# Layer 0's first weights split once instead of folded per batch, its products run over two batches, and the kernel written out without loops

## The chip, the cores and the metric

The kernel runs on one core of a Trainium2 chip. The metric is device microseconds of one execution. The kernel before took 238.53 us (median of 3 runs, 236.06 to 241.9).

## The reference, cut to what matters

For 8 batches of 256 tokens by 256 features, two layers with residuals:

```
# layer 0; A, B: common and expert factors stacked, 32 rows, the expert chosen per batch
h  = relu(x @ wi.T + 2 * (x @ A1.T) @ B1)          # 256 -> 1024
x1 = x + h @ wo.T + 2 * (h @ A2.T) @ B2            # 1024 -> 256
# layer 1; the last 64 of 256 outputs by an expert chosen per batch
g   = gelu(x1 @ fc1.T + b1)                        # 256 -> 1024
out = x1 + concat(g @ fc2.T, g @ expert.T) + bias
```

## The kernel before

All products run in fp32r, and each operand is split into a rounded part `_hi` and the rest `_lo`. `products` (L231 to L233) makes three matmuls of each: hi by hi, hi by lo, lo by hi. The rounding is ACT's, the subtraction that makes `_lo` is DVE's (`lo_w` L542, `lo_h` L547, `lo_g` L553, `lo_x1` L568) or POOL's (factors L521, x L526, expert columns L710, fc1 and fc2).

Layer 0 goes batch by batch. The low-rank pair is folded into the base weight: `fold1` (L247, for wi) and `fold2` (L258, for wo) multiply the factors into the bank `ps_w` in four slices of 512 columns; for each slice DVE adds the base weight (`sum_w`, L537), ACT rounds (`round_w`, L383), DVE subtracts (`lo_w`). `unit_a` (4 per batch, two banks `ps_a`) makes x by wi with 256 columns a matmul; ACT's `relu` (L388) and DVE's `lo_h` empty the bank. `unit_b` adds h by wo into `ps_b`; `sum_x1` adds x. Layer 1 goes by pairs of batches, 512 columns a matmul, one pair behind: `unit_c` (fc1), `gelu`, `lo_g`, `unit_d` (fc2: one product over 512 columns, then two of 256 for the columns that hold the experts).

The order is written out by hand in `step`, 16 places to a pair: every place has a piece of layer 0 for this pair and a piece of layer 1 for the pair before. Pair 0 stands alone, pairs 1 and 2 are a loop, pair 3 and a last layer 1 close it. Engines run their own instructions strictly in order and meet at semaphores. Loads lie on SP's queue, except the first x and wi, which ACT starts. Before its data come, PE runs 31 matmuls on zeros (L354).

Of the kernel before, what the change touches and what calls it, by code (L numbers as in the profile page):

```python
# [18 lines left out]
FACW = F + D  # L40
F2W = D + P
GROUPS = P // RANK
WARM_UP = 31
FIRST = D + FJ * P


def program(nc, x, experts_in, factors, wi, wo, fc1, fc2, bias1, bias2, idx, out):
# [4 lines left out]
    with ExitStack() as ctx:  # L52
# [9 lines left out]
        def f(ap):  # L62

            return ap.bitcast(f32)
# [3 lines left out]
        x_raw = sb("x_raw", [P, 2, DC * T])  # L68
        fac_raw = [sb(f"fac{n}_raw", [P, FACW]) for n in (1, 2)]
        wi_raw = sb("wi_raw", [P, NJ, DC * FJ * P])  # L70
        wo_raw = sb("wo_raw", [P, NJ, FJ * D])
        fc_raw = sb("fc_raw", [P, FC * D])
        expert_raw = sb("expert_raw", [P, 2, FC * PART + 1])
# [3 lines left out]
        x_hi, x_lo = (sb(f"x_{s}", [P, 2, DC * T], f32r) for s in ("hi", "lo"))  # L77
        fac = [sb(f"fac{n}", [P, FACW], f32r) for n in (1, 2)]
        w1_hi, w1_lo = (sb(f"w1_{s}", [P, NJ, DC * FJ * P], f32r) for s in ("hi", "lo"))
        w2_hi, w2_lo = (sb(f"w2_{s}", [P, NJ, FJ * D], f32r) for s in ("hi", "lo"))  # L80
        h_hi, h_lo = (sb(f"h_{s}", [P, NJ, FJ * T], f32r) for s in ("hi", "lo"))
# [3 lines left out]
        g_hi, g_lo = (sb(f"g_{s}", [P, FC, T2], f32r) for s in ("hi", "lo"))  # L85

        zero = sb("zero", [P, 512], mybir.dt.bfloat16)
        scratch = sb("scratch", [P, 1])
        w_sum = sb("w_sum", [P, 2, 512])
        g_full = sb("g_full", [P, 2, T2])  # L90
        x1 = sb("x1", [P, DC, T2])
        x1_bias = sb("x1_bias", [P, DC, T2])
# [39 lines left out]
        bias_added = sem("bias_added")  # L132
        out_made = sem("out_made")

        def expert_cols(t, v):
            return t[:, :, (1 + v) * P + PART:(2 + v) * P]

        block = ctx.enter_context(nc.Block())


        @block.sync
        def _(sp):
            def load_factors(n, row, first=False):

                skip = 0 if first else RANK // 2
                for g in range(GROUPS):
                    sp.dma_start(fac_raw[n][g * RANK + skip:(g + 1) * RANK, :],
                                 factors[bass.ds(row, 1), n, skip:RANK, :].rearrange("a r n -> (a r) n"))\
                        .then_inc(in_fac[n], 16)

            def load_x(b, u):
                sp.dma_start(x_raw[:, u, :], x[bass.ds(b, 1), :, :].rearrange("a p n -> (a p) n"))\
                    .then_inc(in_x[u], 16)

            def load_expert(p, u, row):
                sp.dma_start(expert_raw[:, u, :],
                             experts_in[bass.ds(row, 1), :, :].rearrange("a p n -> (a p) n"))\
                    .then_inc(in_expert, 16)

            def row0(b):  # L160
                return sp.value_load(idx_sb[0:1, bass.ds(b, 1)], min_val=0, max_val=factors.shape[0] - 1)

            def row1(b):
                return sp.value_load(idx_sb[0:1, bass.ds(b + B, 1)], min_val=0, max_val=experts_in.shape[0] - 1)

            def store(q):
                for c in range(DC):
                    sp.wait_ge(out_made, DC * q + c + 1)
                    sp.dma_start(out[bass.ds(q, 1), :, c * T2:(c + 1) * T2].rearrange("a p n -> (a p) n"),
                                 x1_bias[:, c, :]).then_inc(out_stored, 16)  # L170

            def step(p, block1=True, last=False):

                for u in range(2):
                    b = 2 * p + u
                    if not last:
                        row = row0(b + 2)

                        sp.wait_ge(fac_ready[0], 3 * (b + 2))
                        load_factors(0, row)  # L180
                    if u == 0 and block1:
                        rows = [row1(2 * p + v) for v in range(2)]

                        sp.wait_ge(expert_ready, 2 * p)
                        sp.wait_ge(bias_added, 2 * p)
                        for v in range(2):
                            load_expert(p, v, rows[v])
                    if not last:

                        sp.wait_ge(fac_ready[1], 3 * (b + 2))  # L190
                        load_factors(1, row)

                        sp.wait_ge(x1_summed, b + 1)
                        load_x(b + 2, u)
                    if u == 0 and not block1:

                        sp.wait_ge(fc1_ready, NJ)
                        sp.dma_start(fc_raw[:, 0:FC * SHARED], fc2).then_inc(in_fc2, 16)
                if block1:
                    store(p - 1)  # L200

            sp.dma_start(idx_sb[:, :], idx).then_inc(in_idx, 16)
            sp.wait_ge(in_idx, 16)
            row = row0(0)
            load_factors(0, row, first=True)
            load_factors(1, row, first=True)
            sp.dma_start(wo_raw[:, :, :], wo).then_inc(in_wo, 16)
            row = row0(1)
            sp.wait_ge(fac_ready[0], 3)
            load_factors(0, row)  # L210
            load_x(1, 1)
            sp.wait_ge(fac_ready[1], 3)
            load_factors(1, row)
            sp.dma_start(fc_raw[:, :], fc1).then_inc(in_fc1, 16)
            sp.dma_start(bias1_sb[:, :], bias1).then_inc(in_bias, 16)
            sp.dma_start(bias2_sb[:, :], bias2).then_inc(in_bias, 16)
            for u in range(2):
                load_expert(0, u, row1(u))
            step(0, block1=False)
            with sp.Fori(1, PAIRS - 1) as p:  # L220
                step(p)
            step(PAIRS - 1, last=True)
            store(PAIRS - 1)
            sp.wait_ge(out_stored, 32 * (PAIRS + 1))


        @block.tensor
        def _(pe):
            def products(acc, w, v, start, stop):

# [4 lines left out]
            def fold1(b, j, bank=None):  # L235

                if bank is ps_first[0]:
                    pe.wait_ge(first_ready, 3)
                elif j == 0 or bank is ps_first[1]:
                    pe.wait_ge(fac_ready[0], 3 * (b + 1))  # L240
                if bank is None:

                    bank = ps_w
                    pe.wait_ge(w_summed, 8 * b + j)
                v = slice(D + j * FJ * P, D + (j + 1) * FJ * P)
                for c in range(DC):
                    mm = pe.matmul(bank[:, c * FJ * P:(c + 1) * FJ * P], fac[0][:, c * P:(c + 1) * P],  # L247
                                   fac[0][:, v], start=True, stop=True)
                mm.then_inc(fold1_done, 1)

            def fold2(b, j):

                if j == 0:
                    pe.wait_ge(fac_ready[1], 3 * (b + 1))
                pe.wait_ge(w_summed, 8 * b + NJ + j)
                for i in range(FJ):
                    k = j * FJ + i
                    mm = pe.matmul(ps_w[:, i * D:(i + 1) * D], fac[1][:, D + k * P:D + (k + 1) * P],  # L258
                                   fac[1][:, 0:D], start=True, stop=True)
# [541 lines left out]
```

## Time and profile before

| | us |
|---|---|
| median of 3 runs | 238.53 |
| the profiled execution, span | 239.3 |
| PE busy in it | 217.6 (91%) |
| DVE busy | 182.1 (76%) |
| ACT busy | 135.7 (57%) |
| POOL busy | 97.0 (41%) |
| last matmul's start to the end of the span | 4.1 |

The profiled execution lies 0.8 us above the median of the runs. A matmul's record lasts longer than its place in the stream, so PE counts as busy without a gap where matmuls follow each other closely; the distance between two starts is what one costs.

### The profile page before, as it was taken

How to read it: one execution, taken by the hardware profiler on the slowest of the kernel's cores; microseconds unless marked ns; L12 is line 12 of the kernel's file. 1: busy time of each engine (PE TensorE's matmuls, PEld its weight loads, DVE VectorE, ACT ScalarE, POOL GpSimd, SP SyncE). 2: the span in 40 equal slices, each digit the busy share in tenths (PEclk: the TensorE clock that was granted, in tenths of full speed). 3: DMA queues.
4: the chain of work that ended last, by engine and by line, in shares of the span. 5: the costliest groups of instructions: out<-in, count | busy, mean ns of one | idle time of the engine just before them, and what ended most of it. 6: DMA issues, size and time to landing. Idle time of an engine off the chain costs nothing.

```text
span 239.3 us, 4123 instructions
## 1 busy us (share of the span) xinstructions
PE 217.6 (91%) x1407; PEld 195.3 (82%) x1407; DVE 182.1 (76%) x229; ACT 135.7 (57%) x217; POOL 97.0 (41%) x68
## 2 busy tenths in 40 slices
PE   8857686969798899999999999999999999999993
PEld 2346685968686799999999999999999999988893
DVE  0079869989899998769899987797999967056602
ACT  2066553836587697542598976513999743029600
POOL 0036728835399470735077706270677100004000
PEclk9967979779999999999999999999999999999999
DMA  6993831150301032112301121203200200010002
GB/s 184 228 253 61 279 85 55 61 170 3 84 16 43 15 96 58 46 46 58 129 3 55 52 90 44 55 14 87 85 1 3 88 3 0 0 70 20 0 0 89
DMA packets 6945, 16.33 MB, mean 68 GB/s; under 512 B 1810, under 2 KB 1810, under 8 KB 6674
## 3 DMA queue, kind: packets, MB, share of 16 engines
q1 hardware_dynamic: 6210, 14.83, 21.1%
q10 hardware_dynamic: 720, 1.31, 1.9%
q8 instruction: 8, 0.13, 0.2%
q14 instruction: 7, 0.06, 0.1%
HBM read 14.03 MB, written 2.10 MB: 67 GB/s over the span
## 4 chain that ended last, share of the span: by engine, by line
PE 68%; DVE 16%; issue 4%; DVEq 0%; ACT 0%
DVE w_lo L542 9%; PE ps_d L232 6%; PE ps_d L231 6%; PE ps_d L233 6%; PE ps_b L232 5%; PE ps_b L231 5%; PE ps_c L231 5%; PE ps_c L232 5%; PE ps_b L233 5%; PE ps_c L233 5%; PE ps_a L231 5%; DVE w_sum L537 5%; PE ps_a L232 5%; PE ps_a L233 5%; PE ps_w L247 3%
## 5 line engine op out<-in xcount | busy, mean ns | idle before, releaser
L521 POOL TENSOR_TENSOR fac<-fac_raw,fac 32x256 fp32r<-32x256 f32 (+1 forms) x42 | 61.3, 1460 | 62.0 <-ACT fac L371 57.9
L542 DVE TENSOR_TENSOR w_lo<-w_sum,w_hi 128x512 fp32r<-128x512 f32 x64 | 69.3, 1083 | 0.1
L383 ACT ACTIVATE w_hi<-w_sum 128x512 fp32r<-128x512 f32 x64 | 40.1, 627 | 40.0 <-DVE w_sum L537 40.0
L231 PE MATMUL ps_a<-x_hi,w_hi 128*128 128x256 f32 x128 | 38.1, 298 | 1.9 <-DVE h_lo L547 1.1
L232 PE MATMUL ps_a<-x_lo,w_hi 128*128 128x256 f32 x128 | 37.7, 294 | 0.0
L233 PE MATMUL ps_a<-x_hi,w_lo 128*128 128x256 f32 x128 | 37.6, 294 | 0.0
L232 PE MATMUL ps_b<-h_lo,w_hi 128*128 128x256 f32 x128 | 37.2, 291 | 0.0
L233 PE MATMUL ps_b<-h_hi,w_lo 128*128 128x256 f32 x128 | 37.2, 290 | 0.0
L231 PE MATMUL ps_b<-h_hi,w_hi 128*128 128x256 f32 x128 | 37.2, 290 | 0.0
L553 DVE TENSOR_TENSOR g_lo<-g_full,g_hi 128x512 fp32r<-128x512 f32 x32 | 30.7, 961 | 4.1 <-ACT g_hi L399 4.1
L388 ACT ACTIVATE h_hi<-ps_a 128x512 fp32r<-128x512 f32 x32 | 18.9, 592 | 21.2 <-PE ps_a L233 21.1
L232 PE MATMUL ps_d<-g_lo,fc_hi 128*128 128x256 f32 (+1 forms) x96 | 30.7, 320 | 0.0
L231 PE MATMUL ps_d<-g_hi,fc_hi 128*128 128x256 f32 (+1 forms) x96 | 30.6, 319 | 0.0
L233 PE MATMUL ps_d<-g_hi,fc_lo 128*128 128x256 f32 (+1 forms) x96 | 30.5, 317 | 0.0
L537 DVE SCALAR_TENSOR_TENSOR w_sum<-ps_w,wo_raw 128x512 f32<-128x512 f32 x32 | 22.0, 686 | 10.0 <-PE ps_w L258 9.0
L231 PEld LDWEIGHTS ps_a<-x_hi,w_hi 128*128 128x128 f32 x128 | 26.0, 203 | 2.8 <-issue 1.3
L233 PEld LDWEIGHTS ps_a<-x_hi,w_lo 128*128 128x128 f32 x128 | 26.0, 203 | 0.0
L232 PEld LDWEIGHTS ps_a<-x_lo,w_hi 128*128 128x128 f32 x128 | 26.0, 203 | 0.0
L231 PE MATMUL ps_c<-x_hi,fc_hi 128*128 128x512 f32 x64 | 25.3, 396 | 0.7 <-DVE x_lo L568 0.7
L537 DVE SCALAR_TENSOR_TENSOR w_sum<-ps_w,wi_raw 128x512 f32<-128x512 f32 x29 | 19.8, 684 | 7.7 <-PE ps_w L247 7.3
L233 PEld LDWEIGHTS ps_b<-h_hi,w_lo 128*128 128x128 f32 x128 | 25.6, 200 | 0.0
L232 PEld LDWEIGHTS ps_b<-h_lo,w_hi 128*128 128x128 f32 x128 | 25.5, 199 | 0.0
(56 smaller groups left out, 406.4 us busy)
## 6 DMA issues: line engine op xcount, KB each, us to landing
fac_raw<-factors_dram SPq DMA_DIRECT2D x56, 80.0 KB, 2.9
expert_raw<-experts_in_dram SPq DMA_DIRECT2D x8, 256.5 KB, 2.8
out_dram<-x_bias SPq DMA_DIRECT2D x8, 256.0 KB, 2.1
x_raw<-x_dram SPq DMA_DIRECT2D x7, 256.0 KB, 2.7
fac_raw<-factors_dram SPq DMA_DIRECT2D x8, 160.0 KB, 7.3
wi_raw<-wi_dram ACTq DMA_DIRECT2D x4, 256.0 KB, 5.7
wo_raw<-wo_dram SPq DMA_DIRECT2D x1, 1024.0 KB, 11.6
fc_raw<-fc_dram SPq DMA_DIRECT2D x1, 1024.0 KB, 5.0
```

Source lines behind the costliest of these rows:

```text
L231: pe.matmul(acc, w[0], v[0], start=start, stop=False, skip_group_check=True)
L232: pe.matmul(acc, w[0], v[1], start=False, stop=False, skip_group_check=True)
L233: return pe.matmul(acc, w[1], v[0], start=False, stop=stop, skip_group_check=True)
L247: mm = pe.matmul(bank[:, c * FJ * P:(c + 1) * FJ * P], fac[0][:, c * P:(c + 1) * P], fac[0][:, v], start=True, stop=True)
L383: act.activation(dst[:, j, :], w_sum[:, j % 2, :], ACT.Copy).then_inc(w_rounded, 1)
L388: act.activation(h_hi[:, j, :], ps_a[j % 2][:, :], ACT.Relu).then_inc(h_rounded, 1)
L521: eng.tensor_tensor(fac[n][rows, cols], fac_raw[n][rows, cols], f(fac[n][rows, cols]), ALU.subtract).then_inc(fac_ready[n], 1)
L537: dve.scalar_tensor_tensor(out=w_sum[:, j % 2, :], in0=bank[:, :], scalar=ALPHA, in1=raw[:, j, :], op0=ALU.mult, op1=ALU.add).then_inc(w_s ...
L542: dve.tensor_tensor(lo[:, j, :], w_sum[:, j % 2, :], f(hi[:, j, :]), ALU.subtract)\
L553: dve.tensor_tensor(g_lo[:, k, :], g_full[:, k % 2, :], f(g_hi[:, k, :]), ALU.subtract)\
```

## The change: what it does

- wi is rounded and split once, at the start (`round_wi`, `lo_wi`), and no longer folded. Its products run over a pair of batches, 512 columns each (`a_base`: 6 matmuls for one of 8 tiles).
- The low-rank term of the first matmul is computed apart: `unit_low` makes 8 matmuls of 256 columns a pair from x and the split A1, ACT and DVE split the result (`low`), and `a_experts` adds one matmul of 256 columns for each batch and tile into the same bank. wo is still folded per batch.
- Factors come as three tables: A1 (32 KB a batch), B1 repeated on four row groups (512 KB), and the pair for wo repeated on three (480 KB). POOL has no work left; its subtractions are DVE's.
- The gelu's split tiles are a ring of four. The order of every engine is written out for each pair, with no loop. In pair 0 all of layer 0's first product comes ahead of the second. In the last layer 1 the 512-column product of fc2 runs for all 8 tiles, then each half of the expert product with a bank of its own. The zero matmuls are 9.

```diff
+            def a_base(p, i):
...
+                elif i >= 2 or p:
+                    pe.wait_ge(h_ready, FC * p + i - 1)
...
+                for c in range(DC):
...
+                    pe.matmul(a_bank(p, i)[:, :], wi_hi[:, j, w], x_hi[:, c, :], start=c == 0, stop=False,
+                    pe.matmul(a_bank(p, i)[:, :], wi_hi[:, j, w], x_lo[:, c, :], start=False, stop=False,
+                    pe.matmul(a_bank(p, i)[:, :], wi_lo[:, j, w], x_hi[:, c, :], start=False, stop=False,
+            def a_experts(p, i):
+                if i == 0:
+                    pe.wait_ge(low_ready, p + 1)
+                for u in range(2):
+                    if i == 0:
+                        pe.wait_ge(b1_ready, 2 * p + u + 1)
+                    mm = pe.matmul(a_bank(p, i)[:, t], b1[:, u, i * P:(i + 1) * P], low[:, t], start=False,
+            def fold(b, j):
+                if j == 0:
+                    pe.wait_ge(f2_ready, b + 1)
+                if b or j:
+                    pe.wait_ge(w_summed, NJ * b + j)
# PE, pair 0
+            a_base(0, 0)
+            a_base(0, 1)
+            unit_low(0)
+            a_base(0, 2)
+            a_base(0, 3)
+            for i in range(4):
+                a_experts(0, i)
+            unit_a(0, 4)
+            unit_a(0, 5)
+            fold(0, 0)
+            unit_a(0, 6)
+            fold(0, 1)
+            unit_a(0, 7)
# PE, pair p
+                    unit_a(p, 0)
+                    unit_a(p, 1)
+                    unit_c(q, 0)
+                    unit_a(p, 2)
+                    fold(b, 0)
+                    unit_c(q, 1)
...
+                    unit_a(p, 5)
+                    fold(b, 3)
+                    unit_d(q, 0)
...
+                for j in range(NJ):
+                    unit_b(b, j)
+                    if p == 0 and j < 2:
+                        fold(b, 2 + j)
+                    if j:
+                        fold(b + 1, j - 1)
+                    if p and not (hold and j >= 2):
+                        unit_d(q, 4 + j)
+                for j in range(NJ):
+                    unit_b(b + 1, j)
+                    if j == 0:
+                        fold(b + 1, NJ - 1)
+                    if j == 2 and p + 1 < PAIRS:
+                        unit_low(p + 1)
+            q = PAIRS - 1
+            unit_d(q - 1, 6)
+            unit_d(q - 1, 7)
# ACT
+            def round_expert(q):
+                    act.wait_ge(d_done, DC * FC * q)
...
+                    round_f2(b)
+                    relu(p, 0)
...
+                    round_w(b, 1)
+                    if p == 1:
+                        round_fc2(0)
+                        round_fc2(1)
+                    gelu(q, 2)
# DVE, pair 0 (first part), pair p (second part, cut)
+            lo_h(0, 0)
+            lo_f2(0)
+            for i in range(1, 6):
+                lo_h(0, i)
...
+                    sum_w(b, 1)
+                    if p == 1:
+                        lo_fc2()
+                    lo_g(q, 2)
+                    lo_w(b, 1)
+                    lo_h(p, 4)
+                    sum_w(b, 2)
...
+                sum_w(b + 1, 2)
+                sum_x1(b)
...
+                lo_expert(p)
+                if more:
+                    lo_low(p + 1)
+                sum_x1(b + 1)
+                lo_x1(b + 1)
```

## Rows read from the trace of the kernel before

**Rows 1.** The page: PE's busy time; PE's granted clock in 40 slices.

```profile
PE 217.6 (91%) x1407; PEld 195.3 (82%) x1407; DVE 182.1 (76%) x229; ACT 135.7 (57%) x217; POOL 97.0 (41%) x68
...
PEclk9967979779999999999999999999999999999999
```

**Rows 2.** Windows: length, busy of PE, PEld, DVE, ACT, POOL, clock, DMA share, GB/s.

```profile
0.00:14.12 14.12, 9.75 (x32) 3.65 (x32) 1.59 (x5) 3.37 (x5) 0.28 (x5) 0.99 0.85 210
14.12:62.68 48.56, 37.60 (x233) 35.21 (x233) 43.79 (x53) 27.09 (x42) 28.35 (x19) 0.83 0.37 111
62.68:81.84 19.16, 16.62 (x100) 13.90 (x100) 18.36 (x19) 13.69 (x24) 14.58 (x8) 1.00 0.16 45
81.84:235.40 153.56, 153.56 (x1044) 142.52 (x1044) 117.54 (x154) 91.56 (x148) 53.83 (x37) 1.00 0.14 43
```

**Rows 3.** Waits of PE, 14.12 to 62.68 us: total, times, longest.

```profile
PE ps_w L247 <- DVE w_sum L537: 4.5, 3, 2.2
PE ps_w L258 <- DVE w_sum L537: 4.1, 3, 1.7
```

**Rows 4.** Timeline of PE: start, length; 48 matmuls of 512 columns, 6 of 256.

```profile
62.68 0.51 PE L258 MATMUL ps_w<-fac 128*128 128x256 f32 x2 [1.08 <-DVE w_sum L537]
...
213.18 0.40 PE L231 MATMUL ps_c<-x_hi,fc_hi 128*128 128x512 f32 x1
...
223.87 0.39 PE L233 MATMUL ps_c<-x_hi,fc_lo 128*128 128x512 f32 x1
...
234.62 0.28 PE L231 MATMUL ps_d<-g_hi,fc_hi 128*128 128x256 f32 x1
...
235.21 0.28 PE L233 MATMUL ps_d<-g_hi,fc_lo 128*128 128x256 f32 x1
```

**Rows 5.** DVE: groups by line: count, busy us, mean ns, idle before.

```profile
L542 DVE TENSOR_TENSOR w_lo<-w_sum,w_hi 128x512 fp32r<-128x512 f32 x64 | 69.3, 1083 | 0.1
L665 DVE TENSOR_TENSOR fac<-fac_raw,fac 64x768 fp32r<-64x768 f32 x1 | 0.9, 950 | 0.0
L661 DVE TENSOR_TENSOR fac<-fac_raw,fac 32x256 fp32r<-32x256 f32 x2 | 0.8, 418 | 11.7 <-ACT fac L371 11.6
```

**Rows 6.** Timeline of DVE around 82 us.

```profile
82.31 0.68 DVE L542 TENSOR_TENSOR w_lo<-w_sum,w_hi 128x512 fp32r<-128x512 f32 x1
82.91 0.68 DVE L553 TENSOR_TENSOR g_lo<-g_full,g_hi 128x512 fp32r<-128x512 f32 x1
```

**Rows 7.** ACT: groups by line.

```profile
L383 ACT ACTIVATE w_hi<-w_sum 128x512 fp32r<-128x512 f32 x64 | 40.1, 627 | 40.0 <-DVE w_sum L537 40.0
L371 ACT ACTIVATE fac<-fac_raw 128x1280 fp32r<-128x1280 f32 x15 | 18.9, 1258 | 0.0
```

**Rows 8.** Timeline of DVE, ACT and PE around 16 us.

```profile
15.03 0.69 DVE L537 SCALAR_TENSOR_TENSOR w_sum<-ps_w,wi_raw 128x512 f32<-128x512 f32 x1
...
15.75 0.63 ACT L383 ACTIVATE w_hi<-w_sum 128x512 fp32r<-128x512 f32 x1 [1.79 <-DVE w_sum L537]
...
16.50 0.68 DVE L542 TENSOR_TENSOR w_lo<-w_sum,w_hi 128x512 fp32r<-128x512 f32 x1
...
17.33 0.55 PE L231 MATMUL ps_a<-x_hi,w_hi 128*128 128x256 f32 x1 [0.69 <-DVE w_lo L542]
```

**Rows 9.** Window of all engines while the first loads run; GB/s last.

```profile
2.00:13.00 11.00, 8.93 (x30) 3.37 (x28) 0.26 (x1) 2.40 (x4) 0.00 (x0) 1.00 0.98 241
```

**Rows 10.** DMA issues: count, KB each, median us to landing.

```profile
wi_raw<-wi_dram ACTq DMA_DIRECT2D x4, 256.0 KB, 5.7
```

**Rows 11.** Timeline of the end, on DVE and SP's queue.

```profile
234.89 1.33 DVE L575 TENSOR_TENSOR x_bias<-ps_d,x_bias 128x512 f32<-128x512 f32 x2 [7.60 <-PE ps_d L233]
...
235.61 1.03 SPq L169 DMA_DIRECT2D out_dram<-x_bias  x2
```

**Rows 12.** Windows of PE alone around 51 us: busy us, granted clock.

```profile
48.00:51.40 3.40, 1.55 (x11) 1.00 0.74 256
51.40:54.80 3.40, 3.40 (x19) 0.50 0.10 25
```

More of the change, by code:

```diff
@@ L40, with program @@
 FACW = F + D
+K2 = 3 * RANK
 F2W = D + P
[L42 to L47, printed above, removed]
+RING = 4
+WARM_UP = 9
+def program(nc, x, a1_table, b1_table, f2_table, experts_in, wi, wo, fc1, fc2, bias1, bias2, idx, out):
     f32, f32r, i32 = mybir.dt.float32, mybir.dt.float32r, mybir.dt.int32
@@ L168, in store @@
                     sp.wait_ge(out_made, DC * q + c + 1)
[L169 to L200, printed above, removed]
@@ L222, in _ @@
-            step(PAIRS - 1, last=True)
+            for c in range(DC):
+                sp.wait_ge(in_x[c], 16)
+            load_x(1)
+            load_a1(1)
+            sp.wait_ge(wi_ready, NJ)
+            sp.dma_start(raw[:, :], fc1).then_inc(in_fc1, 16)
+            sp.wait_ge(b1_ready, 1)
+            load_b1(2)
+            sp.wait_ge(b1_ready, 2)
+            load_expert(0)
+            sp.wait_ge(f2_ready, 1)
+            load_f2(1)
+            sp.wait_ge(fc1_ready, NJ)
+            sp.dma_start(raw[:, 0:FC * SHARED], fc2).then_inc(in_fc2, 16)
@@ L352, in _, with unit_d @@
-            pe.wait_ge(zeroed, 1)
-            for _ in range(WARM_UP):
-                pe.matmul(ps_a[1][:, :], zero[:, 0:P], zero[:, :], start=True, stop=True)
-            for j in range(NJ):
-                fold1(0, j, ps_first[j])
-            step(0, block1=False, first=True)
-            with pe.Fori(1, PAIRS - 1) as p:
-                step(p)
-            step(PAIRS - 1, last=True)
-            step(PAIRS, block0=False)
+            def unit_d(q, k):
+                unit_d0(q, k)
+                unit_d1(q, k)
@@ new lines, in _ @@
+            pe.wait_ge(zeroed, 1)
+            moving = zero[:, :].unsqueeze(1).broadcast_to([P, 4, P])
+            for _ in range(WARM_UP):
+                pe.matmul(ps_a[1][:, :], zero[:, :], moving, start=True, stop=True)
+            a_base(0, 0)
[9 more added lines that the diff above has]
+            unit_a(0, 6)
@@ L364, in _ @@
+            q = PAIRS - 1
+            unit_d(q - 1, 6)
+            unit_d(q - 1, 7)
+            for k in range(FC):
+                unit_c(q, k)
+            for k in range(FC):
+                unit_d0(q, k)
+            pe.wait_ge(expert_ready, 2 * q + 2)
+            for v in range(2):
+                acc = (ps_d[1], ps_w)[v][:, 0:T]
+                for k in range(FC):
+                    mm = d1_products(q, k, v, acc, k == 0)
+                mm.then_inc(d_done, 1)
         @block.scalar
@@ new lines, in round_f2, with round_w @@
+            def round_f2(b):
+                act.wait_ge(in_f2, 16 * (b + 1))
+                if b:
+                    act.wait_ge(fold_done, NJ * b)
+                act.activation(f2[0:K2, :], f2_raw[0:K2, :], ACT.Copy).then_inc(f2_rounded, 1)
+            def round_w(b, j):
+                n = NJ * b + j
+                act.wait_ge(w_summed, n + 1)
+                if b:
+                    act.wait_ge(b_done, n - NJ + 1)
+                act.activation(w2_hi[:, j, :], w_sum[:, n % 2, :], ACT.Copy).then_inc(w_rounded, 1)
@@ L524, in split_x @@
-        def split_x(eng, b, u):
-            eng.wait_ge(x_rounded, b + 1)
-            eng.tensor_tensor(x_lo[:, u, :], x_raw[:, u, :], f(x_hi[:, u, :]), ALU.subtract)\
-                .then_inc(x_ready, 1)
+            round_x(0, 0)
+            round_wi(0)
+            round_x(0, 1)
+            round_wi(1)
+            round_a1(0)
+            round_wi(2)
+            round_wi(3)
+            round_b1(0)
+            round_low(0)
+            round_b1(1)
+            round_f2(0)
+            for i in range(6):
+                relu(0, i)
@@ L529, in _, with lo_x @@
+            act.wait_ge(in_bias, 32)
+            q = PAIRS - 1
+            for k in range(FC):
+                gelu(q, k)
         @block.vector
         def _(dve):
-            def sum_w(n, j, done, done_n, raw, bank=ps_w, first=False):
-                dve.wait_ge(done, done_n)
-                if not first or j >= 2:
+            def lo_x(p, c):
+                dve.wait_ge(x_rounded, DC * p + c + 1)
+                dve.tensor_tensor(x_lo[:, c, :], x_raw[:, p % 2, c, :], f(x_hi[:, c, :]), ALU.subtract)\
+                    .then_inc(x_ready, 1)
@@ new lines, in _ @@
+            dve.memset(zero[:, :], 0.0).then_inc(zeroed, 1)
+            lo_x(0, 0)
+            lo_wi(0)
+            lo_x(0, 1)
+            lo_wi(1)
+            lo_a1(0)
+            lo_wi(2)
+            lo_wi(3)
+            lo_b1(0)
+            lo_low(0)
+            lo_b1(1)
+            lo_h(0, 0)
+            lo_f2(0)
+            for i in range(1, 6):
+                lo_h(0, i)
+            sum_w(0, 0)
+            lo_h(0, 6)
+            lo_w(0, 0)
+            sum_w(0, 1)
+            lo_h(0, 7)
@@ new lines, in _ @@
+            lo_w(0, 1)
+            for p in range(PAIRS):
+                b = 2 * p
+                q = p - 1
+                more = p + 1 < PAIRS
+                if p:
+                    lo_f2(b)
+                    lo_h(p, 0)
+                    lo_h(p, 1)
+                    lo_g(q, 0)
+                    lo_h(p, 2)
+                    sum_w(b, 0)
+                    lo_g(q, 1)
+                    lo_w(b, 0)
+                    lo_h(p, 3)
+                    sum_w(b, 1)
+                    if p == 1:
+                        lo_fc2()
+                    lo_g(q, 2)
+                    lo_w(b, 1)
+                    lo_h(p, 4)
+                    sum_w(b, 2)
+                    lo_g(q, 3)
+                    lo_w(b, 2)
+                    lo_h(p, 5)
+                    sum_w(b, 3)
+                    lo_g(q, 4)
+                    lo_w(b, 3)
+                    lo_h(p, 6)
+                    lo_g(q, 5)
+                    lo_h(p, 7)
+                    lo_f2(b + 1)
+                    lo_g(q, 6)
+                    lo_g(q, 7)
+                else:
+                    sum_w(b, 2)
+                    lo_w(b, 2)
+                    sum_w(b, 3)
+                    lo_w(b, 3)
+                    lo_f2(b + 1)
+                if more:
+                    lo_b1(b + 2)
+                    lo_x(p + 1, 0)
+                sum_w(b + 1, 0)
+                if more:
+                    lo_x(p + 1, 1)
+                lo_w(b + 1, 0)
+                if more:
+                    lo_a1(p + 1)
+                if p == 0:
+                    lo_fc1(0)
+                    lo_fc1(1)
+                sum_w(b + 1, 1)
+                if p == 0:
+                    lo_fc1(2)
+                lo_w(b + 1, 1)
+                if p == 0:
+                    lo_fc1(3)
+                sum_w(b + 1, 2)
+                sum_x1(b)
+                lo_w(b + 1, 2)
+                sum_w(b + 1, 3)
+                lo_x1(b)
+                lo_w(b + 1, 3)
+                if p and more:
+                    make_out(q)
+                if more:
+                    lo_b1(b + 3)
+                lo_expert(p)
+                if more:
+                    lo_low(p + 1)
+                sum_x1(b + 1)
+                lo_x1(b + 1)
+                if p and not more:
+                    make_out(q)
@@ L749 @@
+            q = PAIRS - 1
+            for k in range(FC):
+                lo_g(q, k)
+            dve.wait_ge(d_done, DC * FC * q + FC)
+            out_first(q)
+            dve.wait_ge(d_done, DC * FC * q + FC + 1)
+            out_half(q, 0, ps_d[1][:, 0:T])
+            dve.wait_ge(d_done, DC * FC * q + FC + 2)
+            out_half(q, 1, ps_w[:, 0:T]).then_inc(out_made, 1)
 def kernel(**inputs):
```

844 lines of the change are left out of this document (414 added, 430 removed).

## The prediction

> **What bounds the kernel now.** I read the page first, then windows by stage, then what PE waits for, then the price of each kind of instruction. PE is busy 91% of the span [rows 1], but not evenly [rows 2]: until 14.12 us it has only the zero matmuls; from there to 62.68 us, where pair 1 begins [rows 4], it is busy 37.6 of 48.6 us at a mean clock of 0.83, while DVE is busy 43.8; to 81.84 us it has small gaps; then comes a stream of 153.6 us without a gap at full clock. So there are two regimes. In the first pair DVE and the way from one engine to the next bound the kernel: of PE's waits there 8.6 us end with DVE's `w_sum`, the fold's addition [rows 3]. Later PE's columns do, and DVE (117.5 of 153.6 us) and POOL are hidden: taking work from them there gives nothing by itself. The page's slices show the clock's falls in the first pair only [rows 1].
>
> **Prices.** 48 matmuls of 512 columns start 10.69 us apart from first to last, 0.23 each; of 256 columns five steps take 0.59, so 0.12 [rows 4]. Pairing batches therefore saves hardly anything: two of 256 cost 0.24, one of 512 costs 0.23. One subtraction of 512 columns on DVE averages 1.08 us [rows 5], but 0.68, with starts 0.60 apart, where POOL does not disturb it [rows 6]; with POOL idle I take 0.68 and 0.60 throughout. Per column 256 and 768 give 1.04 ns [rows 5], so 1024 columns 1.14 between starts and `lo_f2` (256 and 1024) 1.48. ACT: 0.63 for 512, 1.26 for 1280 [rows 7], 1.05 for 1024. Handing over costs 0.03 from DVE to ACT, 0.12 from ACT to DVE, 0.15 from DVE to PE [rows 8]; from PE I take 0.2, a matmul's record reaching past its place.
>
> The Trainium skill, "TensorE: Matmul & The Clock Gate", section "Back-to-back issue gap", gives 131 ns for a sustained matmul of 512 columns; by that the 192 new base matmuls would cost 19 us less and the sum below would be some 226 us. The trace disagrees: 0.23 for that width [rows 4].
>
> **What the change moves on PE.** A pair loses 16 fold matmuls and gains 16 expert and 8 low-rank ones of 256 columns; 96 of 256 become 48 of 512. That is +8 x 0.12 - 48 x 0.01, about +0.5 us a pair: nothing won in the stream. From the start of pair 1 on PE has: three times first product 8 x (6 x 0.23 + 2 x 0.12) = 13.0, second 96 x 0.12 = 11.5, fold 1.9; four times fc1 48 x 0.23 = 11.0 and fc2 24 x 0.23 + 48 x 0.12 = 11.3; two low-rank of 1.0. Sum **170.4 us**; before, 62.68 to 235.40 took 172.7 [rows 2].
>
> **The first pair.** The first x and wi are 1.57 MB on ACT's queue; A1 and twice B1 on SP's add 1.11, the first wo pair 0.49. At 241 GB/s from 2 us on [rows 9] B1 is in at 13.1 and the pair at 15.1. wi lands earlier (5.7 us after its issue [rows 10]); 24 base matmuls and the low-rank ones (6.5 us) run from about 7, beside these loads. `b1` of batch 1 is rounded and split by 15.5, then the expert matmuls end the tiles. But ACT's `round_f2` (15.1 to 16.3) lies ahead of the first `relu`, and `lo_f2` behind the first `lo_h`. Tiles 4 to 7 reuse two banks, each behind relu 0.6, `lo_h` 0.68, handing over and 1.62 of matmuls, and by the orders written out they end at 26. The first second-product unit waits for `lo_w` until 26.6, the next until 29.8. Fold 3 ends at 31.5, and then PE must wait for the whole round of batch 1's factors: 0.2 + `sum_w` 0.69 + `round_w` 0.63 + `round_f2` 1.26 + 0.12 + `lo_f2` 1.48 + 0.15, about 4.5 us, to 36. The next folds wait for sums that stand on DVE behind 1.14 of `b1`, x, A1 and the four fc1 parts, which were partly POOL's: fold 1 ends at 38.5, fold 2 at 43.2, x1 of batch 0 at 47.7. From there batch 1's second product with the low-rank unit (6.9 us) runs to **54.8**, where pair 1 starts. Added: half clock. In the old stage it averaged 0.83 [rows 2]; on 27 us of matmuls that is 5.6 us more, of which I put half, 3.0, on the path. Ends: 0 and 8 (all of it, and the start still cold). So pair 1 starts at **57.8**, 4.9 earlier than before. The ends of the whole stage are 43 (DVE's busy time alone, below) and 63.
>
> **New waits after it**, each an instruction in order ahead of the one that PE needs:
> - At a pair's border tile 2 needs `lo_h` of tile 0, behind `round_f2`, `relu` on ACT and `lo_f2`, `lo_h` on DVE: 2.85 us after `lo_x1`, of which fc1's tile covers 1.5. With 0.4 for x1 this is 1.7 a border for pairs 2 and 3, 0.7 for pair 1: **4.1**.
> - In pair 1 fc2 is split in the middle: ACT 1.4 + 0.6, then DVE 1.67 + 0.60 (1536 and 512 columns) stand between `sum_w` 1 and 2. Fold 3 needs `sum_w` 2; counted from tile 3 that comes at 9.8 where PE arrives at 6.6: **3.2**. POOL did the subtraction before, off the path.
> - In pair 3 nothing lies between the last fold and batch 7's second product, which waits for `sum_w` and `sum_x1`: 0.2 + 0.6 + 0.69 + 0.15 = **1.6**.
> - Before the last layer 1, `round_expert` waits for all of fc2 of pair 2, and `lo_expert` stands ahead of `sum_x1` and `lo_x1` of batch 7: 0.2 + 0.25 + 0.63 + 0.63 + 0.12 + 0.6 + 0.69 + 0.63 + 0.12 + 0.68 + 0.15: **4.7** with PE idle; queued behind it is all of fc1.
> Sum **13.6**, with 5 and 19 as ends. The end: one DVE operation of 256 columns instead of two in 1.33 us before the last store [rows 11], 0.3 less: **3.7** after the last matmul, from 4.0.
>
> DVE after the first pair: per pair 8 `lo_h`, 8 `lo_g`, 8 `sum_w`, 8 `lo_w` at 0.60, two `lo_f2`, two `b1`, and some 7 us of smaller ones make 32 of PE's 50 us; ACT 30. Both are covered by the stream; if they were not, PE would wait at the folds. SP's loads grow by 0.38 MB a batch; DMA's share in the stream is 0.14 [rows 2], so they hide there.
>
> **Sum:** 57.8 + 170.4 + 13.6 + 3.7 = 245.5 us, against 239.3 of the same execution. That execution lies 0.8 above the median of the runs; in medians I say 245, 2.7% slower.
>
> **Rivals.**
> - *The first pair is bound by DVE's busy time alone, and faster.* For: DVE was busy 90% of the old stage [rows 2]; half of `w_lo` and POOL's disturbance are gone. Its work is 32 operations at 0.60 for h and w (h 8, sums 8, w 8, fc1 4, x1 4), 2 `lo_f2`, 2 `b1` and 3.2 of smaller, 27.7 us; from 15.5 pair 1 would start at 43.2, and the total is 231. It needs PE, ACT and DVE each to run ahead; against it, only two banks, two `w_sum` buffers and one `ps_w` let them. Chance 0.17.
> - *The waits after the first pair hide, no change.* The stream before runs 153.6 us without a gap [rows 2], so such hand-written orders can cover. Then only the last 4.7 stay: 57.8 + 170.4 + 4.7 + 3.7 = 236.6. Against: each wait above is an order within one engine. Chance 0.27.
> - *The clock falls after the new waits, slower still.* After a stretch in which PE was busy 1.55 of 3.4 us, the clock was 0.50 for the next 3.4 [rows 12], which costs 1.7. Two to four such falls after waits of 1.7 to 4.7 us give 249 to 252. Against: the small gaps from 62.68 to 81.84 brought none. The Trainium skill, "TensorE: Matmul & The Clock Gate", section "HAM oscillation — how this bites in real kernels", speaks against this change: idle stretches between bursts of matmuls bring the half rate back each time. Chance 0.14.
>
> **Numbers.** My forecast has 0.42, of which 0.08 lies under 243.3. About 2% is what a measurement of this kernel tells from no change (233.8 to 243.3). Faster 0.17, from the first rival; same 0.27 + 0.08 = 0.35; slower 0.34 + 0.14 = 0.48. The likeliest case alone spans 241 to 250; to leave out no more than 2 in 10 the range takes in the second rival, most of the first and the third: 232 to 252.
>
> **What will show it.** Pair 1's first base matmul at 55 to 61 us; PE idle 4 to 5 us after the first pair's fold 3, and again before the last fc1; a wait at fold 3 of pair 1 on `w_sum`; base matmuls 0.23 apart. If pair 1 starts before 48, or the stream after it has less than 5 us of gaps, I am wrong.

## The result, and the profile after

The kernel after takes **256.91 us** (median of 5 runs, 256.51 to 258.63) against 238.53 (236.06 to 241.9): ratio 1.0804 [1.0742, 1.0866]. It is slower, as forecast, but by 18 us instead of 6.5, and beyond the range (252). Ratios here leave out the runs that lie more than 1.5% above the fastest of the same kernel; the kernel before varies most.

The page of the kernel after, PE's busy line and the granted clock, answers to [rows 1]:

```profile
PE 221.1 (86%) x1225; PEld 189.4 (74%) x1225; DVE 143.8 (56%) x215; ACT 120.3 (47%) x192; POOL 0.2 (0%) x4
...
PEclk9999988689998999999999999999999997977999
```

DVE lost 38 us of work, POOL all of it, and no engine but PE is busy for more than 56%; yet the span grew by 17.4. The clock, which before fell in the first pair only, now also falls in pair 1 (about 80 us) and near the end. The windows by stage of the kernel after (columns as in [rows 2]; the second ends at pair 1's first base matmul, the third at the last matmul's issue):

```profile
0.00:6.16 6.16, 4.02 (x9) 1.20 (x9) 0.65 (x2) 2.52 (x4) 0.20 (x4) 1.00 0.54 177
6.16:57.37 51.21, 36.42 (x192) 31.37 (x193) 33.79 (x51) 24.66 (x40) 0.00 (x0) 0.90 0.53 161
57.37:253.53 196.16, 180.49 (x1026) 156.84 (x1024) 108.89 (x164) 93.15 (x148) 0.00 (x0) 0.97 0.15 47
253.53:256.70 3.17, 0.16 (x2) 0.00 (x0) 0.48 (x1) 0.00 (x0) 0.00 (x0) 1.00 0.22 83
```

The first pair ends 5.3 us earlier than in [rows 2]. The loss is all in the third window: its matmuls (1024, and two that reach in from the window before) at the forecast's prices are 170.4 us, so 25.8 of its 196.2 are waits and slow clock. What PE waits for, 57.37 to 256 us, kernel after (total, times, longest; columns as in [rows 3], which has the first pair):

```profile
PE ps_w L312 <- DVE w_sum L689: 5.7, 3, 3.9
PE ps_c L243 <- DVE x_lo L722: 4.2, 1, 4.2
PE ps_a L264 <- DVE h_lo L700: 3.5, 3, 1.2
PE ps_b L243 <- DVE x L715: 1.7, 1, 1.7
PE ps_a L282 <- DVE low L664: 0.5, 2, 0.3
```

These are the forecast's places: fold 3 in pair 1, the last fc1, three borders, batch 7's x1. One was not forecast: fold 3 in pairs 2 and 3 waits as well. Timeline of PE in the kernel after (start, length, idle before and what ended it): the first pair's wait for the factors of batch 1, a border, fold 3 of pairs 1 and 2.

```profile
36.55 0.79 PE L312 MATMUL ps_w<-f 96*128 96x256 f32 x2 [4.28 <-DVE f L679]
...
63.73 0.50 PE L264 MATMUL ps_a<-x_hi,wi_hi 128*128 128x512 f32 x1 [1.18 <-DVE h_lo L700]
...
65.69 0.40 PE L243 MATMUL ps_c<-x_hi,fc_hi 128*128 128x512 f32 x1
...
67.07 0.39 PE L264 MATMUL ps_a<-x_hi,wi_hi 128*128 128x512 f32 x1
...
79.41 0.51 PE L312 MATMUL ps_w<-f 96*128 96x256 f32 x2 [3.85 <-DVE w_sum L689]
...
134.48 0.50 PE L312 MATMUL ps_w<-f 96*128 96x256 f32 x2 [0.95 <-DVE w_sum L689]
```

From 65.69 to 67.07 are six steps of 512 columns, 0.23 each: the price of [rows 4] holds. Why do the sums come late while DVE is about half busy? DVE and ACT in pair 2 of the kernel after, one place from sum to sum (two views; the third column is the engine):

```profile
124.88 0.68 DVE L689 SCALAR_TENSOR_TENSOR w_sum<-ps_w,wo_raw 128x512 f32<-128x512 f32 x1
127.50 0.69 DVE L706 TENSOR_TENSOR g_lo<-g_full,g_hi 128x512 fp32r<-128x512 f32 x1 [1.94 <-ACT g_hi L523]
128.11 0.69 DVE L695 TENSOR_TENSOR w_lo<-w_sum,w_hi 128x512 fp32r<-128x512 f32 x1
128.71 0.68 DVE L700 SCALAR_TENSOR_TENSOR h_lo<-ps_a,h_hi 128x512 fp32r<-128x512 f32 x1
129.31 0.68 DVE L689 SCALAR_TENSOR_TENSOR w_sum<-ps_w,wo_raw 128x512 f32<-128x512 f32 x1
```

```profile
125.59 0.63 ACT L500 ACTIVATE w_hi<-w_sum 128x512 fp32r<-128x512 f32 x1 [1.35 <-DVE w_sum L689]
126.13 0.67 ACT L514 ACTIVATE g_full<-ps_c,bias_sb 128x512 f32<-128x512 f32 x1
126.83 0.63 ACT L523 ACTIVATE g_hi<-g_full 128x512 fp32r<-128x512 f32 x1
127.37 0.58 ACT L507 ACTIVATE h_hi<-ps_a 128x512 fp32r<-128x512 f32 x1
```

It is a **ring over two engines**: each works strictly in its written order and hands the other what it needs next, so the length of one turn sets the pace, not the work of either. The sum frees ACT's `w_hi` (0.71 after the sum's start), behind it stand the gelu (0.54) and its copy (0.70); only then can DVE do `g_lo` (0.67), and in its written order `w_lo`, `h_lo` and the next sum stand behind that (0.61 + 0.60 + 0.60). One turn takes 4.43 us. PE needs for such a place a tile of the first product, a tile of fc1 and a fold slice: 12 x 0.23 + 4 x 0.12 = 3.24. The sums fall behind by about 1.2 a place although DVE stands idle for 1.94 of it.

The windows of PE alone around the last fc1, kernel after (length, busy, clock, DMA share, GB/s; answers to [rows 12]):

```profile
221.30:224.60 3.30, 3.04 (x20) 1.00 0.00 0
224.60:228.50 3.90, 0.00 (x0) 0.89 0.00 0
228.50:234.40 5.90, 5.88 (x14) 0.50 0.23 89
234.40:242.30 7.90, 7.90 (x36) 1.00 0.00 0
```

After 3.9 us of idleness 14 matmuls run at 0.42 each, at the lower of the clock's two levels (1.2 and 2.4 GHz): 14 x 0.19 = 2.7 us more. And DVE's subtraction, POOL now being idle (answers to the first of [rows 5], 1083 ns):

```profile
L695 DVE TENSOR_TENSOR w_lo<-w_sum,w_hi 128x512 fp32r<-128x512 f32 x32 | 22.0, 687 | 5.0 <-ACT w_hi L500 4.2
```

### The profile page after: what moved, and what is told of

It is laid out like the page before. It is cut to its first block, busy times and chain, and to the rows that moved or that the text cites. A ratio compares the mean times of both kernels' runs of the same rounds, so it can differ in the third digit from the quotient of the medians.

```text
span 256.7 us, 3311 instructions
## 1 busy us (share of the span) xinstructions
PE 221.1 (86%) x1225; PEld 189.4 (74%) x1225; DVE 143.8 (56%) x215; ACT 120.3 (47%) x192; POOL 0.2 (0%) x4
## 4 chain that ended last, share of the span: by engine, by line
PE 50%; DVE 25%; ACT 10%; DMA 6%; issue 6%; SPq 2%; ACTq 0%; DVEq 0%
PE ps_d L244 6%; PE ps_d L243 5%; PE ps_d L245 5%; DVE w_sum L689 5%; PE ps_c L243 4%; PE ps_c L244 4%; PE ps_c L245 4%; PE ps_b L243 4%; PE ps_b L244 4%; PE ps_b L245 4%; DMA f_raw<-f_dram 3%; DVE h_lo L700 3%; DVE w_lo L695 3%; ACT f L493 2%; DMA b_raw<-b_dram 2%
## 5 line engine op out<-in xcount | busy, mean ns | idle before, releaser
L500 ACT ACTIVATE w_hi<-w_sum 128x512 fp32r<-128x512 f32 x32 | 20.2, 632 | 68.7 <-DVE w_sum L689 68.7
L243 PEld LDWEIGHTS ps_b<-h_hi,w_hi 128*128 128x128 f32 x128 | 26.8, 210 | 8.3 <-DVE x L715 6.3
L264 PE MATMUL ps_a<-x_hi,wi_hi 128*128 128x512 f32 x60 | 24.9, 415 | 6.4 <-DVE h_lo L700 5.2
L514 ACT ACTIVATE g_full<-ps_c,bias_sb 128x512 f32<-128x512 f32 x32 | 21.9, 683 | 17.8 <-PE ps_c L245 17.8
L244 PE MATMUL ps_c<-x_lo,fc_hi 128*128 128x512 f32 x64 | 26.7, 418 | 0.0
L245 PE MATMUL ps_c<-x_hi,fc_lo 128*128 128x512 f32 x64 | 26.4, 413 | 0.0
L244 PE MATMUL ps_d<-g_lo,fc_hi 128*128 128x256 f32 (+1 forms) x80 | 25.8, 323 | 0.0
L700 DVE SCALAR_TENSOR_TENSOR h_lo<-ps_a,h_hi 128x512 fp32r<-128x512 f32 x30 | 20.3, 686 | 9.6 <-ACT h_hi L507 9.0
L695 DVE TENSOR_TENSOR w_lo<-w_sum,w_hi 128x512 fp32r<-128x512 f32 x32 | 22.0, 687 | 5.0 <-ACT w_hi L500 4.2
L268 PE MATMUL ps_a<-x_lo,wi_hi 128*128 128x512 f32 x60 | 24.1, 402 | 0.0
L272 PE MATMUL ps_a<-x_hi,wi_lo 128*128 128x512 f32 x60 | 23.9, 398 | 0.0
```

The lines of the kernel that those rows point to most:

```text
L243: pe.matmul(acc, w[0], v[0], start=start, stop=False, skip_group_check=True)
L244: pe.matmul(acc, w[0], v[1], start=False, stop=False, skip_group_check=True)
L245: return pe.matmul(acc, w[1], v[0], start=False, stop=stop, skip_group_check=True)
L264: pe.matmul(a_bank(p, i)[:, :], wi_hi[:, j, w], x_hi[:, c, :], start=c == 0, stop=False, skip_group_check=True)
L268: pe.matmul(a_bank(p, i)[:, :], wi_hi[:, j, w], x_lo[:, c, :], start=False, stop=False, skip_group_check=True)
L272: pe.matmul(a_bank(p, i)[:, :], wi_lo[:, j, w], x_hi[:, c, :], start=False, stop=False, skip_group_check=True)
```

## Experiments

Theory: waits made by the written orders of ACT and DVE, and the falls of the clock after them, are the loss. Rivals: the extra low-rank matmuls, or work given from POOL to DVE. Unless another base is named, the edit is to the kernel after, and the experiments are counted in the order below. Times are medians. The kernel before, run beside them, had medians from 238.63 to 239.22, so a difference under 1 us says little.

**1. Last pair: expert's weights behind x1.** ACT and DVE alike.

```diff
-                round_expert(p)
                 if more:
+                    round_expert(p)
                     round_low(p + 1)
                 round_x1(b + 1)
+                if not more:
+                    round_expert(p)
```

> In the last pair alone, x1 of batch 7 is summed, rounded and split ahead of the expert columns (ACT and DVE), so the last fc1 no longer waits until fc2 of pair 2 is done. Theory (orders within an engine make PE wait, and the clock falls after long waits): the wait of 4.3 us before the last fc1 goes, and with it the half clock of its first 12 matmuls (2.7 us); 256.9 becomes 249.5 to 251. Rival (PE has more to stream, or the chip is slower in a kernel without loops): the wait goes, but another takes its place at the last fc2, and less than 2 us come off.

Measured 250.22 us (249.1 to 254.48), 1.047 [1.0376, 1.0563]. The 4.2 us wait and the slow stretch after it are gone: 6.7 us, their 4.2 + 2.7.

**2. Zero matmuls in that wait.** The wait stays; PE only is kept working.

```diff
             unit_d(q - 1, 7)
+            for _ in range(20):
+                pe.matmul(ps_w[:, :], zero[:, :], moving, start=True, stop=True)
```

> The wait before the last fc1 stays, but PE fills it with 20 matmuls on zeros (512 columns) into a bank that is free then. Theory that the clock fell because PE stood idle: the last fc1's 48 matmuls start 0.23 us apart from the first on, and 2 to 3 us come off, 254 to 255. Rival (these matmuls are slow for another reason, such as their operands or the code's loading): they stay at 0.43 for the first dozen and the time stays at 257, or grows by up to 1.

Measured 254.07 (252.68 to 254.6), 1.0638 [1.0558, 1.0717]: 2.8 less. Windows of PE in this kernel, the same stretch:

```profile
220.10:224.20 4.10, 4.10 (x26) 1.00 0.00 0
224.20:228.60 4.40, 4.40 (x21) 1.00 0.00 0
228.60:234.40 5.80, 5.80 (x27) 1.00 0.24 90
```

fc1's first stretch takes 27 matmuls in the time of 14 above. So the fall is a price of its own, beside the wait's.

**3. Borders: f2 behind the first two tiles.** DVE alike.

```diff
-                    round_f2(b)
                     relu(p, 0)
                     relu(p, 1)
+                    round_f2(b)
```

> At the three borders between pairs the rounding and splitting of the wo factors go behind relu and lo_h of tiles 0 and 1. Theory: the wait of tile 2 on lo_h (1.34 us each time) goes and fold 0 waits at most 0.3 instead: 3 to 4 us off, 253 to 254. Rival (the wait only moves to the fold, which needs these factors): under 1 us off.

Measured 253.44 (250.53 to 254.94), 1.058 [1.0462, 1.0697]: 3.5 less. The 1.2 us waits on `h_lo` are gone; 0.25 each came back at the next fold.

**4. fc2 split at the end of pair 0** instead of in the middle of pair 1 (DVE alike).

```diff
-                    if p == 1:
-                        round_fc2(0)
-                        round_fc2(1)
...
+                if p == 0:
+                    round_fc2(0)
+                    round_fc2(1)
```

> fc2 is rounded and split at the end of pair 0, ahead of b1 of batch 3, and not between the sums of pair 1. Theory: the wait at fold 3 of pair 1 falls from 4.0 to about the 1.1 that pairs 2 and 3 show, and the half clock after it (1.5 us) goes; pair 1 starts up to 1.5 us later: 3 to 5 us off, 252 to 254. Rival (DVE has too much work in pair 1 wherever it stands): the wait stays above 3 us, or as much is lost at the start of pair 1; within 1 us of 256.9.

Measured 253.69 (252.26 to 255.06), 1.063 [1.0537, 1.0724]: 3.2 less. Fold 3's wait in pair 1 fell from 3.85 to 0.93, which is what the ring makes in the other pairs, and the clock's fall behind it went. At the start of pair 1 PE waited 1.27 for the low-rank split, as it did not in the kernel after; but experiments 2 and 5, which leave the split where it was, show 1.22 and 2.01 there, so this price of the move is not shown.

**5. The ring opened:** each `lo_g` one place later, behind the next sum.

```diff
                     lo_h(p, 2)
                     sum_w(b, 0)
-                    lo_g(q, 1)
+                    lo_g(q, 0)
                     lo_w(b, 0)
...
```

> DVE's subtraction for each gelu tile goes one place later, behind the next fold's sum; nothing else moves. Theory: the wait at fold 3 of pairs 2 and 3 (1.1 us each) comes from a ring over DVE and ACT (sum_w, round_w, gelu with its copy, lo_g, lo_w, lo_h, next sum_w: 4.43 us between two sums, where PE needs 3.27); behind this cut sums follow every 3.3 us, the waits go, and pair 1's falls from 4.0 to about 3: 2 to 4 us off, 253 to 255. Rival (DVE's or ACT's load, not the ring): the sums stay 4.4 us apart, no change within 1 us.

Measured 253.32 (251.76 to 253.56), 1.0632 [1.0555, 1.071]: 3.6 less. Sums on DVE in this kernel:

```profile
125.50 0.68 DVE L689 SCALAR_TENSOR_TENSOR w_sum<-ps_w,wo_raw 128x512 f32<-128x512 f32 x1
...
129.21 0.68 DVE L689 SCALAR_TENSOR_TENSOR w_sum<-ps_w,wo_raw 128x512 f32<-128x512 f32 x1
...
132.93 0.68 DVE L689 SCALAR_TENSOR_TENSOR w_sum<-ps_w,wo_raw 128x512 f32<-128x512 f32 x1
```

They are 3.7 apart, not 4.43, with the same work on each engine, and fold 3's waits in pairs 2 and 3 are gone. The written order made the ring. It is shorter, not gone: 3.7 is more than the 3.3 expected and the 3.24 that PE needs, because `h_lo` still waits for ACT's `h_hi`, which stands behind the gelu and its copy (0.71 + 0.54 + 0.70 + 0.54 + 0.61 + 0.61 = 3.71). Over the three turns of a batch that is 1.4 us more than PE needs, and no wait of PE in pairs 2 and 3 shows it; pair 1's fold 3 still waits 3.42.

**6. A buffer of its own for batch 1's factors** (the first pair's 4.28 us), so that they are rounded and split before batch 0's last two sums.

```diff
+        def f2_of(b):
+            return g_hi.ap().rearrange("p r n -> p (r n)")[:, 0:FACW] if b == 1 else f2[:, :]
...
+                    round_f2(b + 1)
                     round_w(b, 2)
                     round_w(b, 3)
-                    round_f2(b + 1)
```

> Batch 1's wo factors get a buffer of their own (the gelu ring, idle in pair 0) and are rounded and split before the last two sums of batch 0. Theory: in pair 0 the wait of 4.4 us between fold 3 and the next fold goes; part comes back as a wait for DVE's sums, so pair 1 starts 2 to 4 us earlier: 253 to 255. Rival (the first pair is bound by DVE's work or by the loads): pair 1 starts within 1 us of 57.4 and the time stays at 256 to 258.

A miss: 256.16 (255.87 to 256.29), 1.0768 [1.0695, 1.0841]. The wait fell from 4.28 to 1.75, but PE then waited 1.79 for a sum that it had not waited for before, and pair 1 started at 57.21 instead of 57.37 (in experiments 1, 2, 3 and 5, which leave the first pair as it is, at 55.66 to 57.29). In the first pair that wait is not the bound.

**7. The expert matmuls left out.** The first layer lacks the low-rank term of its first product; the low-rank product, its split and all other waits stay.

```diff
-                    mm = pe.matmul(a_bank(p, i)[:, t], b1[:, u, i * P:(i + 1) * P], low[:, t], start=False,
-                                   stop=u == 1, skip_group_check=True)
```

> The 16 matmuls a pair that add the low-rank term in PSUM are left out (so layer 0 lacks that term); the low-rank product itself, its splits and the waits on them stay. Theory that waits cost the time: about 16 x 0.12 = 1.9 us a pair less to stream, some 5 to 7 us in all, 250 to 252, and every wait of the changed kernel is still there. Rival (this way to add the term is what makes the kernel slow): 12 us or more come off, 245 or less.

A miss for both: 256.58 (254.78 to 258.1), 1.0779 [1.0691, 1.0867]. What PE waits for there, 58 to 252 us:

```profile
PE ps_w L310 <- DVE w_sum L687: 7.9, 6, 4.1
PE ps_c L243 <- DVE x_lo L720: 5.0, 3, 4.2
PE ps_a L264 <- DVE h_lo L698: 3.5, 3, 1.2
PE ps_b L243 <- DVE x L713: 1.7, 1, 1.7
PE ps_a L264 <- DVE low L662: 0.7, 2, 0.3
```

64 matmuls of 0.12 less, 7.7 us, and the time stays. The windows ahead of pair 1's first base matmul and behind it:

```profile
6.16:59.04 52.88, 37.62 (x177) 31.74 (x177) 34.58 (x52) 24.94 (x40) 0.00 (x0) 0.77 0.50 156
59.04:251.89 192.85, 174.10 (x978) 149.50 (x976) 107.96 (x162) 93.25 (x148) 0.00 (x0) 0.96 0.15 48
```

Ahead of pair 1 the mean clock is 0.77 instead of 0.90, and pair 1 starts 1.7 later although PE has 16 matmuls less to do there. Behind it 48 x 0.12 = 5.8 us less have to be streamed, but the stretch is only 3.3 shorter: the waits are 18.8 together, 15.6 in the kernel after. The matmuls are not the loss: PE waits for sums that come at the ring's pace, and more often (six times instead of three).

**8. Together:** 1, 3, 4, 5, 6, and one second-product unit of fc2 kept back to lie ahead of batch 7's second product.

```diff
-                    if p and not (hold and j >= 2):
+                    if hold and j == 3:
+                        unit_d(q, 6)
+                    elif p and not (hold and j >= 2):
...
-            unit_d(q - 1, 6)
```

> All moves together: expert columns of the last pair behind x1, wo factors behind relu and lo_h, fc2 split in pair 0, the gelu subtraction one place later, one fc2 tile of pair 2 moved in front of batch 7's second product, and a second buffer for batch 1's wo factors. Theory: the single gains add up but for the falls of the clock that they share: 233 to 238, below the kernel before (238.5 to 239.2). Rival (waits move to the next engine): 243 or more.

Measured 238.25 (237.27 to 239.61), 1.0013 [0.9977, 1.0049]: the old time, just above the theory's 238. Waits of PE, 62 to 240 us, in this kernel, and, from the view of 0 to 62 us, one more that lies behind pair 1's start (55.05):

```profile
PE ps_c L246 <- DVE x_lo L728: 0.8, 1, 0.8
PE ps_w L315 <- DVE f L685: 0.5, 2, 0.3
PE ps_a L285 <- DVE low L670: 0.5, 2, 0.3
PE ps_b L246 <- DVE x L721: 0.3, 1, 0.3
...
PE ps_a L285 <- DVE low L670: 2.3, 1, 2.3
```

4.4 us of waits are left of 15.6. Only the orders of ACT, DVE and PE and one buffer for batch 1's factors were changed, and the time of the kernel before is back. The unit kept back has no run of its own; behind it batch 7's x1 wait falls from 1.7 to 0.3. Two things make up the old time: pair 1 starts 7.6 us earlier than in the kernel before, and the stretch behind its start takes 178.6 us, against 172.7 there.

**9. On 8: batch 0's x1 sum earlier in pair 0,** right behind the second sum of batch 1.

> On top of e10_all, in pair 0 DVE sums x1 of batch 0 right behind the fold sum 1 of batch 1, ahead of two fc1 parts and a further sum. Theory: PE waits 3.8 us there for this sum, so batch 1's second product starts about 2 to 3 us earlier; 235 to 237. Rival (the first pair is bound by DVE's whole list, so the end of it stays): within 1 us of e10_all's 238.25.

A miss by the median: 238.15 (236.73 to 240.34), 0.995 [0.9912, 0.9989]. Pair 1's first base matmul came at 51.87, 3 us earlier, but then PE stood 4.6 for the low-rank split, which stands behind `b1`'s split on DVE and so waits for `b1`'s rounding on ACT. Its load starts on SP's queue at 47.16, behind the last fc load, which waits for fc1's splits:

```profile
45.64 0.34 SPq L215 DMA_DIRECT2D raw<-fc_dram  x1
47.16 0.34 SPq L167 DMA_DIRECT2D b_raw<-b_dram  x1
```

**10. On 9: two fc1 splits and fc2's given back to POOL.**

> On top of e11_x1_first, two of the four fc1 splits and those of fc2 go back to POOL. Theory: DVE's list in pair 0 is 3.5 us shorter and PE's wait for the low-rank split at the start of pair 1 (2.3 us) falls: 1 to 3 us below e11_x1_first. Rival (POOL holds DVE up where both read SBUF, as in the kernel before, where one subtraction took 1.08 us instead of 0.68): no gain or up to 2 us lost.

Measured 241.37 (240.15 to 242.54), 1.0112 [1.0059, 1.0164]: 3.2 above 9, so the rival was right, by more than its 2 us. PE now waits 8.9 for the low-rank split. POOL's pieces in this kernel, then DVE's `b1` split here and in 9:

```profile
43.36 2.53 POOL L655 TENSOR_TENSOR fc_lo<-raw,fc_hi 128x512 fp32r<-128x512 f32 x2 [42.91 <-ACT fc_hi L539]
53.86 3.43 POOL L658 TENSOR_TENSOR fc_lo<-raw,fc_hi 128x1536 fp32r<-128x1536 f32 x1 [7.97 <-ACT fc_hi L545]
57.36 2.12 POOL L661 TENSOR_TENSOR fc_lo<-raw,fc_hi 128x512 fp32r<-128x512 f32 x1
...
55.30 3.07 DVE L692 TENSOR_TENSOR b<-b_raw,b 32x1024 fp32r<-32x1024 f32 x1 [6.87 <-ACT b L491]
...
54.71 1.22 DVE L678 TENSOR_TENSOR b<-b_raw,b 32x1024 fp32r<-32x1024 f32 x1
```

fc2's two pieces start only at 53.86 and take 5.6 us together. Beside them DVE's `b1` split takes 3.07 instead of 1.22, and the two for the expert's columns 2.24 instead of 1.29; both stand ahead of the low-rank split. That is 2.8 of the 3.2, as the rival had it. For these pieces taking POOL away was not what cost the time; the factors' subtractions, 61 of its 97 us before, were not given back.

**11. 8 without the expert matmuls** (the same term missing as in 7).

> e10_all with the 16 low-rank matmuls a pair left out (layer 0 lacks the low-rank term of its first product), as e9_no_expert_mm did in the changed kernel, where it brought nothing. Theory: there the ring over DVE and ACT and the waits bound these stretches and took up what PE saved; with them gone PE's stream bounds, and 48 x 0.12 = 5.8 us come off behind pair 1's start and little before it: 231 to 234. Rival (these matmuls cost nothing anywhere): within 1.5 us of e10_all's 238.25.

Measured 234.92 (233.92 to 235.52), 0.9834 [0.9778, 0.989]: 3.3 below 8, between theory and rival. The same cut gave 0.3 in experiment 7. With the ring open, PE's columns bound part of the time again.

**12. On 9: `b1` of batch 3 loaded, rounded and split first**; fc2's second part and the expert's columns behind it.

```diff
+            sp.wait_ge(b1_ready, 3)
+            load_b1(3)
             sp.wait_ge(fc1_ready, NJ)
```

> On top of e11_x1_first: batch 3's b1 is loaded ahead of SP's wait for fc1's splits and split ahead of fc2's, and in pair 0 the low-rank split, x1 of batch 1 and its split stand ahead of the second fc2 part and of the expert columns. Theory (the end of pair 0 is an order too, on SP's queue and on DVE; the wait of 4.6 us for the low-rank split at pair 1's start comes from there): this wait falls under 1.5 us and 3 to 5 us come off, 233 to 236. Rival (DVE's list as a whole bounds the first pair): less than 1.5 us off 238.15.

Measured **233.83** (232.76 to 235.54), the kernel before beside it 238.66 (234.6 to 241.85): 0.991 [0.9858, 0.9963]. Pair 1's base starts at 51.76, and PE waits 1.5 for the low-rank split instead of 4.6. It is the fastest version, with the change's arithmetic all kept: well below the kernel after, and by the ratio about 1% below the kernel before.

## Why the prediction was right or wrong

The sign, the places of the waits and the first pair were right; the size of the loss was not. All the signs that the prediction named came out, but none of them looked at the clock or at fold 3 of pairs 2 and 3. From 245 to 256.91 are 11.9 us: 256.7 - 245.5 = 11.2 between spans, 0.5 that the forecast took off to reach medians, 1.9 from span to time (258.63 for the span of 256.7), less 1.7 by which this execution lies above the median. The prediction set a span beside a median of times: 239.3 is a span, and by the same 1.9 its execution lay some 2.7 above the median of 238.53, not 0.8 (an estimate from these numbers).

- **First pair:** 57.37 for 57.8; the wait for batch 1's factors 4.28 for 4.5, ending at 36.55 for 36; x1 of batch 0 lets PE go on at 47.83 for 47.7. That it would give the time back if removed was not claimed, and experiment 6 shows that it would not.
- **PE's stream:** the 1024 matmuls forecast, at the price forecast: 0.23 for 512 columns, so pairing saved nothing. Its 170.4 us is this product and was not measured apart from the waits. The Trainium skill's 131 ns ("TensorE: Matmul & The Clock Gate", "Back-to-back issue gap") is not seen here either.
- **Tail:** 3.2 for 3.7.
- **New waits and clock,** 25.8 for 13.6, in us (a wait counts from start to start, so some 0.2 more than the idle time in the rows):

| term | forecast | measured | back when undone |
|---|---|---|---|
| borders | 4.1 | 6.1 | 3.5 (exp. 3) |
| fold 3 in pair 1 | 3.2 | 4.1 | 3.2 with its fall (exp. 4) |
| fold 3 in pairs 2 and 3 | 0 | 2.3 | 3.6 with pair 1's share (exp. 5) |
| batch 7's x1 | 1.6 | 1.9 | in exp. 8 only |
| last fc1 | 4.7 | 4.3 | 6.7 with its fall (exp. 1) |
| clock's falls | 0 | 5.8: 1.5 + 1.6 + 2.7 | 2.8 of them (exp. 2) |
| many small ones | 0 | 1.3 | |

**The step that failed** is "Both are covered by the stream". It weighed DVE's 32 and ACT's 30 us a pair against PE's 50, engine by engine. Both do fit (56% and 47% busy in that window's 196 us), but they hand work to each other in a fixed order, and the turn of 4.43 us does not fit in 3.24. This is the fold 3 wait in pairs 2 and 3, and part of pair 1's; experiment 5 shortens the ring with no work removed and these waits go, 7 shows that it sets the pace even when PE has less to do.

The second failure is the clock, and by size it is the larger: 5.8 of the 12.2 us by which this part of the sum was too low, against 2.3 for the ring in pairs 2 and 3 and up to 0.9 in pair 1; the borders add 2.0. Its fall was held for a rival at 0.14, with 1.7 us each; it should have been part of the likeliest case: three falls, after the three longest waits of the stretch. Experiment 2 shows 2.8 of it as a price by itself. One of the three did not come back: windows behind batch 7's x1 wait in the kernel after and in experiment 1, where the wait is the same 1.7 us:

```profile
213.78:217.50 3.72, 3.72 (x18) 0.54 0.00 0
...
213.66:217.40 3.74, 3.74 (x31) 1.00 0.00 0
```

Experiments 2 to 7 have this wait too, and the clock behind it is 1.00 in all of them. The 1.6 us that it cost here may be why this execution lies 1.7 above the median; the other four have no trace. The Trainium skill ("TensorE: Matmul & The Clock Gate", "HAM oscillation — how this bites in real kernels") speaks of the half rate returning after waits between bursts of matmuls; the trace agrees for the waits of 3.85 and 4.18, shows none after the borders' 1.2, and after 1.7 in one kernel of eight.

That the waits would hide (0.27) is refuted by the rows. The first rival's claim, that a first pair bound by DVE alone would be much faster, found nothing for it: DVE is busy 33.8 of 51.2 us there. Experiments 6, 9 and 12 point to its lists and to SP's order of loads; how the 51 us divide among them stays open.

## What to carry to other kernels

Beside each engine's busy time, price every ring of in-order engines: add what stands in the written order between one result and the next of the same kind, and compare that turn with what the bounding engine needs for the same place. To each long PE wait that this leaves, add the slow matmuls that can follow it. Before giving up a change that costs such waits, reorder: here the same arithmetic went from 256.9 to 233.8 us.

## What was not expected of the hardware

- The same wait does not always cost the same. 1.7 us of idleness before batch 7's x1 cost 1.6 more in the kernel after and nothing in seven others. The 4.2 before the last fc1 left 14 matmuls in the next 5.9 us in the kernel after (0.50) and in experiments 3 and 7, but 19 or 20 in experiments 4, 5 and 6 (0.71 to 0.74). A gain of some 1.5 us read from one execution can be this alone.
- Zero matmuls in an idle stretch kept the clock at its upper level for what follows (experiment 2: 1.00 throughout, 2.8 us less).
- A subtraction on DVE slows down beside one on POOL: 3.07 against 1.22 us in experiment 10, and 1083 against 687 ns on average for 512 columns in the kernels before and after.
